# Seven of fifteen state sums moved to accumulating transfers, and the experts' sum split in two

## What was changed

The sums of the states 1 to 7 leave GpSimd's adder. ScalarE scales all four row tiles of these states, and GpSimd issues a transfer from ytmp to yside that adds on arrival; it waits for the transfer before it to have landed. VectorE no longer reads out row tile 0 of these states; it adds the tile that the transfers summed once, in step 13 ("fold"). The start of y for the next batch, x times the skip plus x, gets its addition from such a transfer too. The weighted sum of the experts is kept in two parts: experts 0 to 7 in acc, and experts 8 to 15 in qkv; ScalarE starts both, the second with expert 8 (`SECOND_SUM`), and GpSimd joins them in step 4 of the next iteration. One of the head mixtures moves from step 15 to step 0 and another from step 2 to step 3. In the last iterations the routing weights are spread into v's buffers instead of those of the attention, and the split of the similarity matrix into two halves of precision comes later in the fill.

```diff
+SECOND_SUM = 8
-MIX_AT = {1: 2, 2: 3}
+MIX_AT = {1: 2, 3: 3}
...
+BY_DMA = list(range(1, 8))
+BY_POOL = [n for n in OFF if n not in BY_DMA]
+FOLD_AT = 13
-READ_ORDER = [(n, k) for n in range(NS) for k in range(2) if k == 0 or n not in OFF]
+READ_ORDER = [(n, 0) for n in BY_POOL] + [(NS - 1, k) for k in range(2)]
...
+def added(b, n):
+
+    if n % NS in BY_DMA:
+        return 16 * (b * len(BY_DMA) + BY_DMA.index(n) + 1)
+    return b * len(BY_POOL) - (len(BY_POOL) if n < 0 else 0) + BY_POOL.index(n % NS) + 1
...
             def add_c(i, n):
 
-                wait(pool, scaled_c, scaled(i, n))
+                pool.wait_ge(scaled_c, scaled(i, n))
                 if n == 0:
 
+                    pool.wait_ge(y_begun, (i + 1) * 16)
                     wait(pool, read_out, i * READS)
+                elif n - 1 in BY_DMA:
+                    pool.wait_ge(landed_c, added(i, n - 1))
                 else:
-                    wait(pool, added_c, scaled(i, n) - 1)
-                g.tensor_tensor(yside[:], y_next[:, 1:4, :] if n == 0 else yside[:], ytmp[:, n % 2],
-                                ALU.add).then_inc(added_c, 1)
+                    pool.wait_ge(added_c, added(i, n - 1))
+                if n in BY_DMA:
+                    first = 1 if n == BY_DMA[0] else 0
+                    g.dma_start(yside[:, first:T, :], ytmp[:, n % 2, first:T, :], accum_op=ALU.add).then_inc(landed_c, 16)
+                else:
+                    g.tensor_tensor(yside[:, 1:T, :], (y_next if n == 0 else yside)[:, 1:T, :], ytmp[:, n % 2, 1:T, :],
+                                    ALU.add).then_inc(added_c, 1)
...
                     if "scan" in on:
+                        if n - 2 in BY_DMA:
+                            add_c(i, n - 2)
                         if n + 2 < NS:
                             b_times_u(i, n + 2)
-                        if n - 2 in OFF:
+                        if n - 2 in BY_POOL:
                             add_c(i, n - 2)
+                    if "attend" in on and n == 4:
+
+                        for k in range(2):
+                            wait_read(pool, i, f"e{NE - 1}.{k}")
+                        g.tensor_tensor(qkv[:], qkv[:], acc[:], ALU.add).then_inc(merged, 1)
...
-                        if n == 8:
+                        if n == 7:
                             wait(pool, pool_prep, step(POOL_PREP, "skip", i + 1))
-                            g.tensor_tensor(y_next[:], y_next[:], xt[:], ALU.add).then_inc(pool_prep, 1)
+                            g.dma_start(y_next[:], xt[:], accum_op=ALU.add).then_inc(y_begun, 16)
...
@@ scale_c, on ScalarE
-                wait(act, added_c, i * SCALES + max(n - 1, 0))
-                for t in (2, 3, 1):
-                    if t == 1:
+                if n - 2 in BY_DMA:
+                    act.wait_ge(landed_c, added(i, n - 2))
+                elif i > 0 or n > 1:
+                    act.wait_ge(added_c, added(i, n - 2 if n > 1 else (-2, -3)[n]))
+                if n == BY_DMA[0]:
+                    wait(act, y_folded, i)
+                for t in (2, 3, 0, 1) if n in BY_DMA else (2, 3, 1):
+                    if t == 1 and n not in BY_DMA:
 
                         act.wait_ge(read_out, read_by_vector(i, n, 0))
-                    ins = a.activation(ytmp[:, n % 2, t - 1, :], hT[t // 2][:, t % 2 * D:(t % 2 + 1) * D], ACT.Copy,
+                    dst = yside[:, 0, :] if t == 0 and n == BY_DMA[0] else ytmp[:, n % 2, t, :]
+                    ins = a.activation(dst, hT[t // 2][:, t % 2 * D:(t % 2 + 1) * D], ACT.Copy,
                                        scale=cs[:, i % 2, t, n:n + 1])
...
+                    if "project" in on and n == 13:
+                        start_sum(i, SECOND_SUM)
...
+            def fold(i):
+
+                dve.wait_ge(landed_c, added(i, BY_DMA[-1]))
+                dve.wait_ge(read_out, read_by_vector(i, FOLD_AT - 1, 0))
+                w.tensor_tensor(y[:], y[:], yside[:, 0, :], ALU.add).then_inc(y_folded, 1)
...
-                        dst = qkv if e == NE - 1 else acc
+                        dst = qkv if e > SECOND_SUM else acc
...
-                    if reads:
+                    if reads and m not in BY_DMA:
                         readout(j, m, 0)
...
@@ TensorE, ahead of the turns of q and k
-                        for k in range(2):
-                            wait_read(pe, i, f"e{NE - 1}.{k}")
+                        pe.wait_ge(merged, i - 1)
```

More of the change, by code:

```diff
@@ L48 @@
 LATE = [e for es in LATE_AT.values() for e in es]
-FIRST_EXPERT = 6
-MIX_AT = {1: 2, 2: 3}
+SECOND_SUM = 8
+MIX_AT = {1: 2, 3: 3}
 OUT_AT = {0: [0, 1], 4: [2], 5: [3]}
@@ L123 @@
 ACT_PREP = ["xn", "abs", "exp", "softplus"]
-POOL_PREP = ["skip", "yinit", "u"]
+POOL_PREP = ["skip", "u"]
 ACT_PROJ = ["xh", "hi0", "hi1"]
@@ L169, in scan_attention_kernel @@
         causal = sb("causal", [P, P], BF16)
-        ones = sb("ones", [P, P])
         restart = sb("restart", [P, T, NE])
@@ L207, in scan_attention_kernel @@
         v = sb("v", [P, 4, CH, L])
-        ytmp = sb("ytmp", [P, 2, T - 1, D])
-        yside = sb("yside", [P, T - 1, D])
+        ytmp = sb("ytmp", [P, 2, T, D])
+        yside = sb("yside", [P, T, D])
         h = sb("h", [P, 2, CH, L])
@@ L226, in scan_attention_kernel @@
         x2 = late[:, 2 * T * L:].rearrange("p (b t c) -> p b t c", b=3, t=T)
+        last_rw = v[:].rearrange("p n h l -> p (n h l)").rearrange("p (k j c) -> p k j c", k=2, j=KO)
         spread_rw = late[:, 0:2 * T * L].rearrange("p (k j c) -> p k j c", k=2, j=KO)
@@ L241, in scan_attention_kernel @@
         outt = sb("outt", [P, T, D])
+        ones = outt[:, 0, 0:P]
         abar = [bank(f"abar{half}") for half in range(CH)]
@@ L266, in scan_attention_kernel @@
         read_out = sem("read_out")
-        scaled_c, added_c = sem("scaled_c"), sem("added_c")
+        scaled_c, added_c, landed_c = sem("scaled_c"), sem("added_c"), sem("landed_c")
+        y_folded = sem("y_folded")
         act_proj = sem("act_proj")
@@ L271, in scan_attention_kernel @@
         rw_stored, rw_spread = sem("rw_stored"), [sem(f"rw_spread{k}") for k in range(2)]
-        v_twice = sem("v_twice")
+        merged = sem("merged")
+        v_twice, y_begun = sem("v_twice"), sem("y_begun")
         mixed = sem("mixed")
@@ L392, in one @@
                     if i + 2 < NB:
-                        e.wait_ge(pool_prep, step(POOL_PREP, "yinit", i + 1))
+                        e.wait_ge(y_begun, (i + 2) * 16)
                         load_x(i + 2)
@@ L406, in one @@
                     for k in range(2):
-                        wait_filled(e, i, "pv" if k else "pt23")
+                        if i == LAST - 1:
+                            wait(e, scan_done, NB * 2 * NS)
+                            wait(e, mixed, (i - 2) * T)
+                        else:
+                            wait_filled(e, i, "pv" if k else "pt23")
                         for odd in range(2):
                             rows = rw_rows[(i - 2) % 2].rearrange("(j h) t -> h j t", h=2)[odd][:, k * 2 * P:(k + 1) * 2 * P]
-                            e.dma_start(spread_rw[odd * HD:(odd + 1) * HD, k],
+                            e.dma_start((last_rw if i == LAST - 1 else spread_rw)[odd * HD:(odd + 1) * HD, k],
                                         rows.partition_broadcast(HD)).then_inc(rw_spread[k], 16)
@@ L429, in _ @@
             g.memset(causal[:], 0.0).then_inc(pool_const, 1)
-            g.memset(ones[:], 1.0).then_inc(pool_const, 1)
+            g.memset(ones, 1.0).then_inc(pool_const, 1)
             g.memset(dtl[:], 1.0).then_inc(pool_const, 1)
@@ L453, in add_c @@
             def add_c(i, n):
-                wait(pool, scaled_c, scaled(i, n))
+                pool.wait_ge(scaled_c, scaled(i, n))
                 if n == 0:
+                    pool.wait_ge(y_begun, (i + 1) * 16)
                     wait(pool, read_out, i * READS)
-                else:
-                    wait(pool, added_c, scaled(i, n) - 1)
-                g.tensor_tensor(yside[:], y_next[:, 1:4, :] if n == 0 else yside[:], ytmp[:, n % 2],
-                                ALU.add).then_inc(added_c, 1)
+                elif n - 1 in BY_DMA:
+                    pool.wait_ge(landed_c, added(i, n - 1))
+                else:
+                    pool.wait_ge(added_c, added(i, n - 1))
+                if n in BY_DMA:
+                    first = 1 if n == BY_DMA[0] else 0
+                    g.dma_start(yside[:, first:T, :], ytmp[:, n % 2, first:T, :], accum_op=ALU.add).then_inc(landed_c, 16)
+                else:
+                    g.tensor_tensor(yside[:, 1:T, :], (y_next if n == 0 else yside)[:, 1:T, :], ytmp[:, n % 2, 1:T, :],
+                                    ALU.add).then_inc(added_c, 1)
             def mix_heads(i, b, t):
@@ L473, in mix_heads @@
                 g.tensor_tensor(mixT[:, t % 2], atT[:, t * P:(t + 1) * P].unsqueeze(1).broadcast_to([P, KO, P]),
```

(61 more changed lines are left out.)

## The program it belongs to

```python
# the scan, for each of 16 sequences (b), 512 time steps (l), 256 channels (d), 16 states (n)
dt = softplus(einsum('blr,dr->bld', dt_lowrank, W_dt) + b_dt)
A_bar = exp(dt_t[:, :, None] * A)
h = A_bar * h + dt_t[:, :, None] * B_t[:, None, :] * x_t[:, :, None]
y_t = einsum('bdn,bn->bd', h, C_t)          # a sum over the 16 states
...
return y + x * D_param
# the attention; rw are the routing weights of 16 experts
q = einsum('bte,bted->btd', rw, einsum('btc,ecd->bted', hidden_states, q_proj))   # k and v alike
attn = einsum('bqk,bkd->bqd', softmax(where(causal, scores, -inf)), v)
mixed = attn[:, :, None, :] * rw[..., None]
return einsum('bted,edc->btc', mixed, o_proj)
```

## Where the time went without the edit

| | |
|---|---|
| time, median of 3 (lowest to highest) | 1453.54 us (1453.47 to 1454.12) |
| the profiled execution's own time; its span | 1451.63 us; 1449.4 us |
| granted TensorE clock, mean, as a share of full speed | 0.952 |
| busy: POOL, DVE, PE, ACT | 1290.4, 1280.8, 1263.6, 892.0 us |
| chain that ended last: POOL, issue, DVE, PE | 43%, 26%, 14%, 13% |

### Profiler output for the unedited kernel

How to read it: one execution, slowest core, us unless ns; L and a number is a source line. 1 busy time by engine, 2 the same in 40 slices (tenths; PEclk the granted TensorE clock), 3 DMA queues, 4 the chain that set the end, 5 groups by cost and what they waited for, 6 DMA issues and landing times.

```text
span 1449.4 us, 29493 instructions
## 1 busy us (share of the span) xinstructions
PE 1263.6 (87%) x10743; PEld 1095.4 (76%) x10743; DVE 1280.8 (88%) x2808; ACT 892.0 (62%) x1902; POOL 1290.4 (89%) x621
## 2 busy tenths in 40 slices
PE   2554969899998989999898989989899999989998
PEld 1434857888787877878787887878788787868896
DVE  6967999999999999999999999999999999899641
ACT  3756658575766758475775758576675847565211
POOL 3999979999999999999999999999999999998122
PEclk8555989999999999999999999999999999999999
DMA  6040303214060413306050321406041330502033
GB/s 234 8 160 1 134 1 118 75 60 147 16 192 14 147 47 118 89 17 190 16 183 9 134 73 62 145 17 192 15 148 45 119 89 17 176 16 61 16 60 87
DMA packets 63619, 124.91 MB, mean 86 GB/s; under 512 B 4146, under 2 KB 54515, under 8 KB 55027
## 3 DMA queue, kind: packets, MB, share of 16 engines
q1 hardware_dynamic: 63474, 123.03, 27.3%
HBM read 113.58 MB, written 9.44 MB: 85 GB/s over the span
## 4 chain that ended last, share of the span: by engine, by line
POOL 43%; issue 26%; DVE 14%; PE 13%; ACT 3%; DMA 2%; POOLq 0%; SPq 0%; DVEq 0%; ACTq 0%
POOL yside L461 21%; POOL v L450 16%; DVE h L838 6%; PE mb L1092 6%; POOL mixT L473 5%; PE mb L1111 3%; PE hT L1079 2%; ACT ytmp L552 2%; DVE qkv L890 1%; DMA late<-rw_rows 1%; DVE acc L890 1%; PE mb L1120 1%; PE mb L1101 1%; DVE y L857 1%; DVE mb L906 1%
## 5 line engine op out<-in xcount | busy, mean ns | idle before, releaser
L838 DVE TENSOR_TENSOR_SCAN h<-abar,v 128x512 f32<-128x512 f32 x512 | 619.8, 1212 | 3.7 <-POOL v L450 2.5
L450 POOL TENSOR_TENSOR v<-u,bb 128x1024 f32<-128x1024 f32 x256 | 604.2, 2364 | 0.1
L540 ACT ACTIVATE abar<-dt,negA 128x512 f32<-128x512 f32 x512 | 355.3, 694 | 332.2 <-DVE h L838 327.8
L1092 PE MATMUL mb<-whi,xhi 128*128 128x192 f16 x2048 | 506.3, 247 | 1.1 <-DVE acc L890 0.8
L1092 PE MATMUL mb<-wlo,xhi 128*128 128x192 f16 x2048 | 506.0, 247 | 0.0
L1092 PE MATMUL mb<-whi,xlo 128*128 128x192 f16 x2048 | 505.9, 247 | 0.0
L461 POOL TENSOR_TENSOR yside<-yside,ytmp 128x768 f32<-128x768 f32 x224 | 413.6, 1847 | 43.3 <-ACT ytmp L552 42.6
L1079 PE MATMUL hT<-ident,h 128*128 128x128 f32 x2048 | 288.4, 287 | 127.1 <-ACT ytmp L552 71.6
L1079 PEld LDWEIGHTS hT<-ident,h 128*128 128x128 f32 x2048 | 241.6, 148 | 162.6 <-DVE h L838 128.5
L890 DVE SCALAR_TENSOR_TENSOR acc<-mb,rws,acc 128x192 f32<-128x192 f32 x896 | 312.8, 407 | 39.8 <-PE mb L1092 37.9
L552 ACT ACTIVATE ytmp<-hT,cs 128x256 f32<-128x256 f32 x720 | 286.7, 465 | 50.3 <-DVE y L857 24.5
(11 more groups left out here) (132 smaller groups left out, 1152.5 us busy)
## 6 DMA issues: line engine op xcount, KB each, us to landing
bb<-b_rows SPq DMA_DIRECT2D x64, 1024.0 KB, 9.2
late<-rw_rows SPq DMA_DIRECT2D x64, 512.0 KB, 7.5
xt<-x_dram SPq DMA_DIRECT2D x16, 512.0 KB, 5.9
out_dram<-outt SPq DMA_DIRECT2D x15, 512.0 KB, 2.9
late<-Wqkv_dram SPq DMA_DIRECT2D x1, 3072.0 KB, 11.7
wo<-Wo_dram SPq DMA_DIRECT2D x1, 1024.0 KB, 7.5
b_rows<-dtl SPq DMA_DIRECT2D x16, 32.0 KB, 1.6
rw_rows<-rwT SPq DMA_DIRECT2D x16, 32.0 KB, 4.5
```

Of the source, the lines that this page charges most:

```text
L450: g.tensor_tensor(v[:, n % 4], u[:, i % 2], bb[:, n, :].unsqueeze(1).broadcast_to([P, CH, L]), ALU.mult).then_inc(v_done, 1)
L540: a.activation(abar[half][:], dt[:, i % 2, half, :], ACT.Exp, scale=negA[:, half, n:n + 1]).then_inc(abar_done, 1)
L838: w.tensor_tensor_scan(h[:, n % 2, half, :], abar[half][:], v[:, n % 4, half, :], 0.0, ALU.mult, ALU.add).then_inc(scan_done, 1)
L1092: ins = m.matmul(dst, s[:, xs, c, t * P:(t + 1) * P], wt[:, c, e * QKV:(e + 1) * QKV], start=j == 0, stop=j == len(parts) - 1)
```

## Forecast, written ahead of the run

GpSimd was taken to pace the 83.2 us batch; relieved, the bound becomes VectorE's about 74 us plus 4.8 idle, 78.9 us, above TensorE's 77.1. Saving 4.3 us over 16 batches, 69 us, gives 1385 us, range 1350 to 1440.

## Measured

Change in run time: +1.4%.

The kernel became slower. It takes 1475.14 us (median of 4 runs, 1471.57 to 1476.02) against 1453.83 us before (4 runs, 1453.47 to 1456.26): a ratio of 1.0141, 95% interval 1.0122 to 1.0160, or about 21 us.

A forecast was written before the change was run, and what follows sets the result against it.

The forecast's parts named there:

- What was taken from the engines: Work per batch: GpSimd from 80.5 to 75 us, VectorE from 78.4 to about 74, TensorE staying at 77.1.
- So the batch should fall to TensorE's and VectorE's bound: Steady batch: GpSimd no longer the bound; VectorE with its idle time kept needs 78.9 us, above TensorE's 77.1.
- The rival: States 1 to 7: each accumulating transfer awaits the previous landing, 6.5 us against 5.2 a step, near 1530 us; slower 0.23.
- The plain transfers of 2.9 to 5.9 us: Landing times of plain 512 KB transfers, from which one that also reads its target was put at perhaps 6.5 us.
- The size of the gain: Per batch 83.2 us falls to 78.9, 4.3 us less; over 16 batches 69 us.
- The other half of the change: Experts' sum in two parts: VectorE loses four weighted additions, 1.4 us a batch; GpSimd gains the join, 1.8 us.

## Afterwards

### Why the prediction was wrong

The prediction was 1385 us, faster, and the kernel took 1475.14 us, slower. The cause of the measured outcome: the seven accumulating transfers form a chain, since each adds to the same buffer and waits for the one before to land, and a landing of 512 KB takes a median of 4.8 us from its issue. The next issue follows half a microsecond after the landing. Call the stretch of a batch from state 1 to GpSimd's add of state 8 its first part: on the mean of nine batches it took 38.9 / 7 = 5.6 us a state, where the kernel before needed 35.0 / 7 = 5.0. Two independent runs show that the chain is the cause: with the sums sent to two buffers by turns, so that a transfer waits only for the one two before (the second buffer is not added in, so the output lacks three states), the kernel took 1439.32 us and the first part 34.6 us; with all waits kept but each transfer cut to 128 KB, which landed in 3.0 us, the kernel took 1428.34 us and the first part 35.2 us.

- **What was taken from the engines: right in the sums.** GpSimd's work was put at 75 us a batch and was 576.21 / 650 x 84.20 = 74.6 us by its records. That it fits so closely is in part luck: the issue of a transfer was guessed at 1 us and took 0.6 us until the next instruction, while the records behind an issue are longer than the work (see the end). TensorE's was put at 77.1 and was 76.7. VectorE's was put at about 74 and was 75.8; its one new addition, the fold, was put at little and took 1.8 us.
- **"So the batch should fall to TensorE's and VectorE's bound": this step failed.** It added up each engine's work, took VectorE's 74 us with its 4.8 us of idle time for the length of a batch, and so put the wait for each landing at nothing. The new bound of the first part was no engine but a latency: in one batch read in detail VectorE was 34.06 of 39.6 us busy there and GpSimd 31.90, and on the mean GpSimd waited 8.9 us a batch ahead of the transfers, 5.5 us of it until a landing.
- **The rival was the right mechanism, with its chance set too low.** The prediction's own way to a loss named this chain, with 6.5 us a transfer against a step of 5.2 us and 9 us lost a batch. Measured were 5.6 us against 5.0 us, and 3.9 us lost in the first part, so the loss was smaller than the 1530 us it gave. It was held less likely because the other large transfers of the loop lie elsewhere in the batch; but a landing takes 4.8 us even there, and with the half microsecond until the next issue, 5.3 us, it is longer than the 5.0 us that it had to fit into. The plain transfers of 2.9 to 5.9 us that were at hand did not exclude it.
- **What was gained was given back elsewhere in the batch.** On the mean of nine batches the rest of the batch, behind the first part, fell from 47.7 to 45.3 us, so the change did help there; the first part rose from 35.0 to 38.9 us and took more than that back, 84.20 against 82.75 us in all. The help came from the split of the experts' sum: with the sum in one part again and the transfers kept, the rest took 47.4 us.
- **The size of the gain was too large even without the chain.** VectorE's 74 us plus the 4.8 us that it idled before gave 78.9 us a batch. With the chain cut by two buffers a batch takes 81.24 us. With 2.2 us of TensorE's work a batch left out as well it took 81.30 us, so TensorE alone does not set it. No run took work from VectorE or GpSimd there, so what sets these 81 us stays open.
- **The other half of the change was worth more than assumed.** With the experts' sum kept in one part and the transfers kept, the kernel took 1494.59 us, so beside these transfers the split into two parts saves 19 us, where it was counted as 1.4 us a batch on VectorE against 1.8 us more on GpSimd.

### What to carry to other kernels

When a sum is moved from an engine to transfers that add into one buffer, cost it as a chain, the landing plus the half microsecond until the next issue for each link, and compare that with the step of the loop where it runs, not only with the engine time saved. Two target buffers by turns give each landing two steps instead of one; what their join at the end would cost was not measured. A relieved engine is worth only what the same stretch of the loop can use, so cut the batch into parts before adding up savings; and the share that an engine has in the chain of waits is no price: with the chain cut TensorE had 50% of it, and taking work from it left the batch as long. And look in the trace whether an edit took what it was meant to take: a fold of 256 columns replaced by a scaling of 8 freed VectorE of 0.25 us, not 1.6, and so tested nothing.

### What the runs showed of the hardware

An accumulating transfer from SBUF to SBUF, issued by GpSimd, landed in medians of 3.0 us for 128 KB, 3.9 us for 384 KB and 4.8 us for 512 KB (x's transfer, and those of the run with two buffers, 4.9 to 5.3 us). The Trainium skill, in DMA: Bandwidth & Descriptors, section "Anatomy of one DMA — SWDGE (gpsimd) path", fits 2.0 us plus the bytes at 436 GB/s to a transfer that GpSimd issues; an estimate by this fit is 2.3, 2.9 and 3.2 us. Here the measurement decides: these transfers took 0.7 to 1.6 us more, and the excess grew with the bytes.

The fold, 128 x 256 with both inputs in SBUF, took a median of 1.8 us where a readout of the same shape, with one input in PSUM, took 0.47 us. The groups of VectorE after, from 560 to 1210 us, then the timeline around one fold, and one fold of the run with two buffers beside which GpSimd did nothing:

```profile
L909 DVE SCALAR_TENSOR_TENSOR y<-hT,cs,y 128x256 f32<-128x256 f32 x56 | 26.1, 465 | 10.6 <-PE hT L1137 10.6
L931 DVE TENSOR_TENSOR y<-y,yside 128x256 f32<-128x256 f32 x8 | 13.4, 1674 | 0.0
```

```profile
760.54 3.97 POOL L486 TENSOR_TENSOR yside<-yside,ytmp 128x768 f32<-128x768 f32 x2
762.98 1.81 DVE L931 TENSOR_TENSOR y<-y,yside 128x256 f32<-128x256 f32 x1
```

```profile
1237.79 0.40 DVE L940 TENSOR_TENSOR y<-y,yside 128x256 f32<-128x256 f32 x1
```

The first began while GpSimd was adding and ended at 764.79 us, 0.28 us after GpSimd's add at 764.51; the ten folds between 420 and 1190 us all ended 0.27 to 0.29 us after such an add. The fold shown last took 0.40 us: GpSimd's add before it had ended at 1236.52, and the next began at 1238.29. The Trainium skill, in SBUF — State Buffer, section "Who interferes with whom", says that a VectorE instruction with two SBUF inputs contends with a GpSimd instruction that reads SBUF, and calls the ports that the two share an exclusive lock; the trace agrees.

GpSimd's products are recorded at 2.65 us after an issue and at 2.36 us before the change, but from one start to the next it is 2.31 us (706.95 to 709.26): the records of neighbours overlap, and the product is not slower (before the change the same distance was 2.31 us too, 700.92 to 703.23).
